# A DLRM tower: layer 2's last step, layer 3 and the last look-ups in another order at the chunk boundary

**Profile.** How to read it: one execution, slowest core, us unless ns; L and a number is a source line. 1 busy time by engine, 2 the same in 40 slices (tenths; PEclk the granted TensorE clock), 3 DMA queues, 4 the chain that set the end, 5 groups by cost and what they waited for, 6 DMA issues and landing times.

```text
span 604.5 us, 12743 instructions
## 1 busy us (share of the span) xinstructions
PE 442.2 (73%) x5585; PEld 327.3 (54%) x5585; DVE 255.1 (42%) x504; ACT 184.8 (31%) x317; POOL 260.9 (43%) x279
## 2 busy tenths in 40 slices
PE   4423995228676799957686799957677699967987
PEld 1211664115454578745464578745454578845866
DVE  2311896013231498404143387413241387423532
ACT  4201565002223224313134224323224214224433
POOL 6774004754645503665446501675655401672000
PEclk9755898555778799955867789976877689975999
DMA  8951002212122111211112211211221210111000
GB/s 207 254 136 35 2 1 66 52 36 57 40 56 54 53 47 53 65 49 46 51 50 66 57 43 44 69 50 36 66 54 56 59 46 23 49 48 25 3 4 1
DMA packets 20112, 33.43 MB, mean 55 GB/s; under 512 B 7918, under 2 KB 10492, under 8 KB 20058
## 3 DMA queue, kind: packets, MB, share of 16 engines
q0 software_dynamic: 8704, 17.84, 11.6%
q1 hardware_dynamic: 11353, 14.78, 9.1%
HBM read 32.60 MB, written 0.01 MB: 54 GB/s over the span
## 4 chain that ended last, share of the span: by engine, by line
PE 66%; issue 25%; DVE 4%; another core or an unknown queue 3%; ACT 2%; DVEq 0%; ACTq 0%
PE gram_bank L585 16%; PE late_bank L545 9%; PE late_bank L546 7%; PE turn_bank L566 7%; PE late_bank L630 6%; PE spare_bank L545 4%; PE spare_bank L546 3%; PE gram_bank L546 2%; PE spare_bank L789 2%; DVE one_hot L1001 1%; PE gram_bank L545 1%; PE spare_bank L669 1%; PE turn_bank L545 1%; PE turn_bank L546 1%
## 5 line engine op out<-in xcount | busy, mean ns | idle before, releaser
L521 POOL DMA_INDIRECT rows<-in_tbl_dram,index x272 | 260.0, 956 | 288.7 <-PE turn_bank L566 192.9
L585 PE MATMUL gram_bank<-turned 128*27 128x26 f32 x4096 | 101.1, 206 | 104.9 <-issue 103.4
L1003 DVE TENSOR_TENSOR one_hot<-table_ids,row_number 125x512 fp32r<-125x512 int32 x216 | 135.8, 682 | 56.5 <-PE spare_bank L546 18.8
L585 PEld LDWEIGHTS gram_bank<-turned 128*27 128x27 f32 x4096 | 70.9, 118 | 144.3 <-issue 143.5
L372 ACT COPY turned<-turn_bank 128x512 f32<-128x512 f32 (+1 forms) x66 | 64.3, 1005 | 169.2 <-remote 113.5
L545 PE MATMUL late_bank<-one_hot,table_hi 125*128 125x512 f32 x144 | 75.8, 526 | 30.2 <-issue 25.4
L343 DVE COPY gram<-gram_bank 124x208 f32<-124x208 f32 x32 | 11.9, 373 | 195.4 <-remote 188.9
L546 PE MATMUL late_bank<-one_hot,table_lo 125*128 125x512 f32 x144 | 69.8, 485 | 0.1
L566 PE MATMUL turn_bank<-ident,rows 128*128 128x128 f32 x288 | 56.9, 328 | 8.5 <-issue 4.2
L545 PEld LDWEIGHTS late_bank<-one_hot,table_hi 125*128 125x128 f32 x144 | 34.4, 239 | 49.5 <-issue 34.7
L566 PEld LDWEIGHTS turn_bank<-ident,rows 128*128 128x128 f32 x288 | 43.6, 172 | 21.5 <-issue 15.8
(11 more groups left out here) (121 smaller groups left out, 489.3 us busy)
## 6 DMA issues: line engine op xcount, KB each, us to landing
table_ids<-in_ids_by_table_dram SPq DMA_DIRECT2D x27, 256.0 KB, 3.2
rows<-in_tbl_dram,index POOLq DMA_INDIRECT x272
turned<-in_tbl_dram SPq DMA_DIRECT2D x6, 448.0 KB
looked_up<-in_tbl_dram SPq DMA_DIRECT2D x3, 448.0 KB, 4.0
rows<-in_r_dense_features_dram SPq DMA_DIRECT2D x16, 64.0 KB
gram<-in_W_top_dram SPq DMA_DIRECT2D x1, 702.0 KB
gram<-in_W_top_dram SPq DMA_DIRECT2D x1, 512.0 KB
turned<-in_tbl_dram SPq DMA_DIRECT2D x6, 52.0 KB
```

Of the source, the lines that this page charges most:

```text
L521: pool.indirect_dma_start(out=rows[:, row % RING_ROWS, :], out_offset=None, in_=tables[f], in_offset=bass.IndirectOffsetOnAxis(ap=index[:, ...
L585: last = pe.matmul(gram_bank[n % 2][q * QUAD:q * QUAD + FEATURES, k * LATER:(k + 1) * LATER], sample, sample[:, 0:LATER], start=True, stop ...
L1003: last = nc.vector.tensor_tensor(hot, table_ids[0:RK, (chunk.n * LOOKUPS + s) % ID_SLOTS, 0:wide], row_number[0:RK, k:k + 1].broadcast_to( ...
```

**Starting point.**

| | before |
|---|---|
| time, median of the timed runs | 614.0 us (lowest 609.03) |
| time of the profiled execution | 606.1 us |
| its span | 604.5 us |
| TensorE matmul / weight load busy | 442.2 us (73%) / 327.3 us (54%) |
| VectorE busy | 255.1 us (42%) |
| ScalarE busy | 184.8 us (31%) |
| GpSimd busy | 260.9 us (43%) |
| mean granted TensorE clock | 0.785 of full speed |

**Reference program.**

```python
e = jnp.stack([tbl_0[ids[:, 0]], ..., tbl_25[ids[:, 25]]], axis=1)      # (2048, 26, 128)
sd = jnp.einsum('bfd,bd->bf', e, dense)
ss = jnp.einsum('bfd,bgd->bfg', e, e)
pairs = ss[:, iu, ju]                                                    # 325 pairs above the diagonal
z = jnp.concatenate([dense, sd, pairs], axis=1)
h = jnp.concatenate([z, dense], axis=1)                                  # 607 wide
h = jnp.maximum(h @ W_top1 + b_top1, 0.0)                                # 512
h = jnp.maximum(h @ W_top2 + b_top2, 0.0)                                # 256
y = h @ W_top3                                                           # 1
```

**Change tried.** The look-up blocks that followed `layer1(chunk, 3)` are now behind the transposes of the following tile and ahead of the last step of layer 2. For a whole chunk layer 2 works on its second bank (`gram_bank[0]`) first, and then on its first (`spare_bank`). `layer3` of a chunk moved into the following chunk, behind the first two turns of that chunk's second tile and its first unit of pair products; this unit waits for both ReLUs of layer 2, since it writes `gram_bank[0]`. `h2` moved to the end of its room, and ScalarE's copies follow the new order.

```diff
@@ -208,7 +208,7 @@
                for room in (looked_up[:, 0:LOOKUPS - 2].rearrange("p s b -> p (s b)"), turned[:].rearrange("p a i f -> p (a i f)"))
                for n in range(room.shape[1] // (K_ROWS * D))][0:LOOKUPS]
         late_room = gram[:].rearrange("p a f -> p (a f)")
-        h2 = late_room[:, 0:N2 * CHUNK].rearrange("p (n b) -> p n b", n=N2)
+        h2 = late_room[:, TILES * GROUPS * LATER - N2 * CHUNK:TILES * GROUPS * LATER].rearrange("p (n b) -> p n b", n=N2)
         half_room = HALF * GROUPS * LATER
         early_pairs_room = late_room[:, half_room:half_room + GROUP * PAIRS]
         half_h2 = late_room[:, half_room:half_room + N2 * HALF * P].rearrange("p (n b) -> p n b", n=N2)
@@ -331,6 +331,10 @@
             return h2[:, n] if part.tiles == TILES else half_h2[:, n]
+        def h2_order(part):
+
+            return range(N2 - 1, -1, -1) if part.tiles == TILES else range(N2)
+
         def copy_products(engine, chunk, n):
@@ -664,13 +668,13 @@
                 wide = width(part)
                 pe.wait_ge(h1_split, part.n * N1 + k + 1)
-                for n in range(N2):
+                for n in h2_order(part):
                     for w, x in ((w2_hi, h1_hi), (w2_hi, h1_lo), (w2_lo, h1_hi)):
                         last = pe.matmul(h2_bank(part, n), w[:, k, n * P:(n + 1) * P], x[:, k % H1_SLOTS, 0:wide],
                                          start=k == 0 and x is h1_hi and w is w2_hi, stop=k == N1 - 1 and w is w2_lo)
                     if k == N1 - 1:
                         last.then_inc(h2_summed, 1)
-                    elif n == N2 - 1:
+                    elif n == h2_order(part)[-1]:
                         last.then_inc(h1_used, 1)
             def layer3(part):
@@ -695,11 +699,23 @@
                 pe.wait_ge(y_copied, LAST.n + 1)
                 pe.transpose(y_rows_bank, y[:], ident[:]).then_inc(y_turned, 1)
+            def first_products(chunk):
+
+
+                turn_rows(chunk, 1, turns_before(0))
+                if chunk.n > 0:
+
+                    pe.wait_ge(h2_made, (chunk.n + 1) * N2)
+                products(chunk, 0, 0)
+                if chunk.n > 0:
+                    layer3(CHUNKS[chunk.n - 1])
+
             def work_off(chunk, following):
+                first_products(chunk)
                 for t in range(TILES):
-                    for u in range(UNITS):
+                    for u in range(int(t == 0), UNITS):
                         if t + 1 < TILES:
                             turn_rows(chunk, t + 1, turns_before(u))
                         products(chunk, t, u)
@@ -717,19 +733,22 @@
                 dense_ahead(chunk, 1)
                 for n in range(N1):
                     layer1(chunk, n)
-                    look_up(following, blocks_after("layer1", n))
+                    blocks = blocks_after("layer1", n)
+                    if n < N1 - 1:
+                        look_up(following, blocks)
                     turn_rows(following, 0, (n,))
                     for k in LAYER2_AFTER[n]:
                         layer2(chunk, k)
                 turn_rows(following, 0, range(N1, TURNS))
+                look_up(following, blocks)
                 layer2(chunk, N1 - 1)
-                layer3(chunk)
             def work_off_last():
+                first_products(LAST)
                 for t in range(HALF):
-                    for u in range(UNITS):
+                    for u in range(int(t == 0), UNITS):
                         turn_rows(LAST, t + 1, turns_before(u))
                         products(LAST, t, u)
                     if t == 0:
@@ -841,9 +860,10 @@
                 for to, made in ((h1_hi[:, n % H1_SLOTS, 0:wide], h1_hi_made), (h1_bank[n][:, 0:wide], h1_made)):
                     nc.scalar.activation(to, h1_bank[n][:, 0:wide], ACT.Relu, bias=b1_sb[:, n:n + 1]).then_inc(made, 1)
-            def relu2(part, n):
-
-                act.wait_ge(h2_summed, part.n * N2 + n + 1)
+            def relu2(part, i):
+
+                n = h2_order(part)[i]
+                act.wait_ge(h2_summed, part.n * N2 + i + 1)
                 nc.scalar.activation(h2_of(part, n), h2_bank(part, n), ACT.Relu, bias=b2_sb[:, n:n + 1]).then_inc(h2_made, 1)
             def copy_output_rows():
@@ -872,6 +892,8 @@
                             copy_rows(act, chunk, t + 1, turns_before(u))
                         if u % 2:
                             copy_products(act, chunk, t * UNITS + u)
+                        if t == 0 and u == 0 and chunk.n > 0:
+                            copy_output(CHUNKS[chunk.n - 1])
                         if u == 1 and t < TILES - 2:
                             place_found(act, chunk, t + 1)
                         if t >= TILES - 2:
@@ -885,12 +907,13 @@
                     copy_found(following, blocks_after("pairs", k))
                 for n in range(N1):
                     relu1(chunk, n)
-                    copy_found(following, blocks_after("layer1", n))
+                    if n < N1 - 1:
+                        copy_found(following, blocks_after("layer1", n))
                     copy_rows(act, following, 0, (n,) if n % 2 == 0 else ())
                 copy_rows(act, following, 0, (4,))
-                for n in range(N2):
-                    relu2(chunk, n)
-                copy_output(chunk)
+                copy_found(following, blocks_after("layer1", N1 - 1))
+                for i in range(N2):
+                    relu2(chunk, i)
             def work_off_last():
                 for t in range(HALF):
@@ -898,6 +921,8 @@
                         copy_rows(act, LAST, t + 1, [g for g in turns_before(u) if g % 2 == 0])
                         if u % 2:
                             copy_products(act, LAST, t * UNITS + u)
+                        if u == 0 and t == 0:
+                            copy_output(CHUNKS[-2])
                         if u == 1 and t == 0:
                             place_found(act, LAST, 1)
                     if t == 0:
```

**Estimate beforehand.** TensorE was taken to set the end where the change acts; 0.5 + 0.8 - 0.2 - 0.2, given as 0.9 to 1.3 us at three boundaries, makes 3 to 4 us off a base near 610: 607 us, range 601 to 613.

**Effect.** The kernel now needs 1.6% more time.

Over ten runs the changed kernel took 617.64 us at the median (613.57 to 624.42), the kernel before 609.89 us over its ten. The ratio is 1.0162 with a 95% interval of 1.0108 to 1.0217: slower by 1.6%. The ratio compares the means of each kernel's fast runs, those within 1.5% of its fastest, and so lies above the ratio of the two medians, 1.0127 (one of the ten runs before took 1800.43 us). The profiled run of the change took 624.9 us (span 623.3), above all its timed runs; a second profile, taken later, is used beside it.

What follows compares the result with a forecast made beforehand.

Steps and rivals of the forecast that it cites:

- the two waits: TensorE's waits at each chunk boundary, for layer 1's low half and layer 2's second ReLU: 0.5 and 0.8 us covered.
- The sum: Gain per chunk boundary: 0.5 + 0.8 - 0.2 - 0.2, given as 0.9 to 1.3 us, three times.
- what follows the waits keeps its length: Behind each chunk boundary: the forecast had no term for the first units of pair products growing longer.
- layer 3 among the products: Layer 3's sixteen products, at the products' pace, cost 2.0 to 2.3 us instead of 1.95: 0 to 0.4 us given back.
- the new wait: First unit waits for the last look-up's copy, placing and layer 2's ReLUs; eight transposes cover nearly all, 0.2 us allowed.
- The rival that was named: Clock falls one slice sooner at each boundary; look-ups and transposes lose 2 to 3 us each, near 615; no separate chance.
- Its sign: For the clock falling sooner: the clock is near half speed in slices just behind a boundary.
- The look-ups' move: Four look-up blocks (eight products) ahead of layer 2's last step cover the `h_lo` wait, half a microsecond per boundary.

**Why the prediction was wrong.**

The prediction was 607 us, 3 to 4 us faster, with a range of 601 to 613; the kernel took 617.64 us at a ratio of 1.0162 [1.0108, 1.0217].

**Main cause.** The change lets the first unit of a chunk's pair products start while GpSimd's gathers run on without a pause, and while gathers run TensorE gets its small products issued at a few per microsecond instead of some sixty. At two of the three boundaries of the first profile that unit took 13.8 and 13.9 us, where it had taken 4.0 and 3.4; from the last unit of a chunk to the third unit of the next the kernel lost 9.8 us in sum over the three, enough for the 1.6% that was measured. (A unit is the pair products of 32 samples, 64 matmul records, 0.74 us of work where nothing holds it up.) Two trials show that it is the gathers. With the later gathers left out, the changed order was faster than the old one, 402.66 against 410.01 us. With everything computed and only the eight gathers held back that would otherwise start about when the first unit does, the changed kernel fell from 629.94 to 615.06 us on the same chip, where the kernel before took 613.07 us.

**Right: the two waits.** The prediction said that the look-ups would cover a wait of half a microsecond for `h_lo` and the transposes with the first unit one of 0.8 us for the ReLU. The waits for `h_lo` fell from 3.4 us in six to 1.9 us in three, layer 3's wait went, and the stretch up to the first unit became 3.0, 2.2 and 2.2 us shorter, of which layer 3's leaving it is some 1.9 us each time. Without gathers the whole change was worth 7.35 us; the two waits are 3.8 us of that, and the rest, in part the clock (0.53 granted around the first two units of a boundary in the old order, 1.00 in the new), wasn't taken apart. The sum itself was added up wrongly: 0.5 + 0.8 - 0.2 less 0 to 0.4 us for layer 3 is 0.7 to 1.1 us a boundary and not 0.9 to 1.3, so 2 to 3.3 us in all; that moves the forecast by less than 1 us.

**The step that failed: that what follows the waits keeps its length.** The sum moved the first unit ahead by some microseconds and took its own length and the next unit's as given. The rows of before had shown bursts of five products with 0.41 us of idle on "issue" between them, and the sum used this pace, for layer 3's sixteen products only. It didn't ask what set the pace. The profile had the answer: gather packets stood beside every slow stretch (17 ns a product without them, 234 ns with 45 or more packets within 1 us), and the kernel before had a pause in the gathers behind layer 3, made by layer 3 itself, in which the first 46 products of the unit passed in 1.1 us. Layer 3's old place had cost 1.95 us and given the first unit its free stretch; with layer 3 later and nothing else changed the kernel took 632.0 us, a ratio of 1.0316, about what the whole change took when it was timed again (629.94 us, 1.0235).

**Wrong in size: layer 3 among the products.** It was put at 2.0 to 2.3 us. At the first and third boundary it took 3.57 us, since the clock had fallen from 1.00 to 0.50 while TensorE idled through the first unit; at the second it lay in the gathers itself and took 5.1 us, in four groups with idle time on "issue" between them. At the full clock, with the later gathers left out, it took 1.95 us among the products too.

**Wrong in size: the new wait.** I allowed 0.2 us for the first unit's wait for layer 2's ReLUs. It was 4.0 us in three, 1.3 us each. At the third boundary the last sums of layer 2 end at 542.39 (542.00 and 0.39 us), and their ReLU starts at 543.87, 1.48 us later; ScalarE was busy with the other ReLU until 543.14, which had itself started 0.76 us behind its sums, and then idled for 0.72 us. Without gathers the last ReLU started 0.04 us behind its sums (181.52 and 0.39 us, then 181.95), and there was no such wait of note (0.7 us on the weight loads in all). ScalarE's starts are late under gathers too. That this has the same root as TensorE's slow issue was not tried.

**The rival that was named** was the clock: one slice sooner at half speed at each boundary, near 615 us. Its sign was that the clock is near half speed just behind a boundary; the slices of before show that behind the first and the third, and 0.6 to 0.7 behind the second. The time came out near 615 us, mostly by another road. The clock did fall sooner, but as a consequence of the starved unit, and it is seen in layer 3's 1.6 us more; what the lower clock cost elsewhere wasn't taken apart.

**The look-ups' move.** By itself it cost 0.46% (1.0014 to 1.0078), its sign also against the forecast. In that kernel the first unit had the same free stretch as before (4.4, 4.2 and 3.2 us), and layer 3 waited 2.43 us for a ReLU at the first boundary, where it had waited 0.78. Why that ReLU came late was not isolated.

**What stays open.** With the eight gathers held back the kernel lost nothing any more, but the gain that the order has without gathers didn't appear either (615.06 against 613.07 us). And it is open what the gathers and TensorE's issue share. The DMA engines were 18% busy in the slowest stretch, so it isn't their bandwidth as a whole. The profile lists 44 packets with 0.72 MB on the queue for instructions, 16 KB each, in the kernel before and in the ones without gathers alike. The Trainium skill, in "Runtime: NRT & Kernel Launch", section "Instruction fetch mechanics", states that an engine's instructions are refilled in 16 KiB blocks, and that crossing such a boundary is mostly hidden. By the size of the packets the trace agrees. The traces speak against a late refill: in the changed kernel no packet on a queue for instructions started between 238.6 and 272.2 us, and the starved first unit lies inside that, from 257.4 to 271.2, with its last 19 products passing in one burst ahead of the next packet. Each packet of 16 KB took 0.9 to 1.4 us in that kernel, and the same without the later gathers. Which other step of the issue gathers slow, no run here shows. The Trainium skill's "SBUF — State Buffer", section "Who interferes with whom", says of SBUF's ports that "PE and ACT never wait on anyone". The traces show TensorE's products and ScalarE's ReLU late under gathers, but not at which step, so they neither bear that out for the ports nor contradict it.

**What to carry to other kernels.**

Where small matmuls idle on "issue", lay the gathers of GpSimd beside them before costing any reordering: work that moves forward may leave the pause in which it ran fast. A wait, or slow work, ahead of many small instructions can be worth more than it costs, and it may hold another engine's work back as well as its own: here layer 3's 1.95 us made the pause in GpSimd's gathers in which the first unit ran. When gathers must overlap small products, keep pauses between short trains: in the old order the same gathers in one train of 20 us took the kernel from 612.6 to 636.8 us.

**What the runs showed of the hardware.**

- Gathers and small products: 17 ns a record with no gather packets near, 71 to 93 ns with 20 to 44 packets within 1 us, 234 to 258 ns with 45 or more; with the later gathers left out, the same TensorE list took 410.01 us instead of 613.31 us.
- Far into a train the slowing is strongest: TensorE started about 14 records a microsecond, weight loads counted, in a train's first 2 us, 5.6 from 8 to 10 us, 1.2 to 2.8 beyond 12 us (changed kernel with fourteen gathers held back until the first unit is done, trains of up to 20.6 us). The DMA engines are then about a fifth busy.
- In starved stretches the groups of products start about 0.71 us apart or a multiple of it (258.05, 258.76 and 259.47 in the changed kernel; 280.03 and 282.84 in that run), with one to five products each.
- The changed kernel came out at a ratio of 1.0162 [1.0108, 1.0217] and, in another session, at 1.0235 [1.0159, 1.0311]; the two intervals overlap. In the first profile the gathers paused inside the first unit at one boundary of three, in the second at none.
